# Layer 1 of a two-layer transformer kernel: a two-count search for the 64th largest score

### What does this kernel compute?

```python
scores = jnp.einsum('bhqd,bhkd->bhqk', q, k) / np.sqrt(DHEAD)        # 16 heads, 64 wide, float32
scores = jnp.where(causal_mask[None, None], NEG_INF, scores)
topk_vals, _ = jax.lax.top_k(scores, TOP_K)                          # TOP_K = 64
threshold = topk_vals[..., -1:]
scores = jnp.where(scores < threshold, NEG_INF, scores)
weights = jax.nn.softmax(scores, axis=-1)
out = jnp.einsum('bhqk,bhkd->bhqd', weights, v)
```

### Which lines change?

- **Two counts.** Count 0 is as before but at a trial for 63.5 keys (`AIM1` 127 for 111). POOL's `move` is two operations: step = balance * pull, trial 1 = step + base (the tables are made in `project_layer1`). Count 1 is at trial 1; its signs are kept in `side` (bf16, two head buffers). There is no trial 2, no power, no `tally` and no `find`.
- **Marks on either side.** POOL's `choose_side` (three operations) says for each row whether 64 or more keys lie above trial 1. `mark` is (score - centre) * sign, with centre 0 or twice the trial, so the 16 keys nearest the trial on the side where the 64th lies come out largest. The row is found where the count is at most 16 off on either side. `pick_sum` gives a key; two new DVE operations of 8 columns (`turn_key`, `put_key`) turn it back into a threshold. `do_again` is unchanged.
- **Sorts.** Tiles 2 to 7 are sorted in three runs for four quarters: three MAX8, and 24 candidates for 32.
- **Gates.** All eight tiles are gated by ACT, with tiles 7 and 6 last; DVE's `gate` is gone.
- **Sequences.** Every engine's section is a new list. A head's pieces now span sections -1 to 4 (before -1 to 3); `place` of head n-1 comes behind `choose_side` of head n on POOL; on DVE six of the eight marks of a head come a section ahead of most of its sorts; ACT's count 1 is spread over most of a section, between exponentials, gates and the next head's count 0. SP issues a head's value load with the later weighing.

The core of the diff:

```diff
-AIM1 = 111.0
+AIM1 = 127.0
+GAIN1 = 0.0128
...
-        FIRST, FINAL = 5, 6
-        COUNTS = 3
...
-        QUARTERS, NARROWEST = 4, 2
+        RUNS, NARROWEST = 3, 2
...
-        GATES = [0, 1, 2, 3, 5, 4]
+        GATES = [0, 1, 2, 3, 5, 4, 7, 6]
...
+        side = r.sb("side", [P, 2, PW], BF16)
...
+                def move(a):
...
+                    pool.wait_ge(seeded, a.m + 1)
+                    pool.wait_ge(tallied[0], a.m * TB + TB)
+                    after(did(pool.tensor_tensor(step1[:, :], balance[:, a.p, 0, :], pull[:, a.p, :], ALU.mult)))
+                    pool.tensor_tensor(trials[:, a.p, 1, :], step1[:, :], base[:, a.p, :], ALU.add).then_inc(moved, 1)
...
+                def choose_side(a):
...
+                    pool.wait_ge(tallied[1], a.m * TB + TB)
+                    wait(pool, cutoff_ready, a.m - 1)
+                    wait(pool, placed, a.m - 1)
+                    pool.wait_ge(moved, a.m + 1)
+                    after(did(pool.tensor_tensor(excess[:, a.p, :], wide[:, :], balance[:, a.p, 1, :], ALU.subtract)))
+                    after(did(pool.tensor_scalar(above2[:, a.p, :], excess[:, a.p, :], 0.0, 2.0, ALU.is_gt, ALU.mult)))
+                    pool.tensor_tensor(centre[:, a.p, :], above2[:, a.p, :], trials[:, a.p, 1, :], ALU.mult).then_inc(sided, 1)
...
+                    seed(late[-1])
+                    move(late[0])
+                    choose_side(late[0])
+                    place(late[1])
...
+                        if s == 0:
+                            act.wait_ge(moved, a.m + 1)
+                            wait(act, marked, (a.m - 1) * TB)
+                        out = side[:, a.p, cols(i)]
+                    act.activation(out, sc[:, a.slot, cols(i)], ACT.Sign, scale=-1.0, bias=trials[:, a.p, c, i:i + 1],
+                                   accum_out=balance[:, a.p, c, i:i + 1]).then_inc(tallied[c], 1)
...
+                    dve.wait_ge(sided, a.m + 1)
+                    dve.scalar_tensor_tensor(below[:, cols(i)], sc[:, a.slot, cols(i)], centre[:, a.p, i:i + 1],
+                                             side[:, a.p, cols(i)], ALU.subtract, ALU.mult).then_inc(marked, 1)
...
+                            for run in range(RUNS):
+                                m = did(dve.max(best[:, a.p, i, run, :],
+                                                below[:, lo + w * run // RUNS:lo + w * (run + 1) // RUNS]))
...
+    quantile = np.stack([point, -GAIN1 / 2 * slope, 3.0 + slope * (GAIN1 / 2) * (widths - AIM1)])
```

More of the change, by code:

```diff
@@ L1686, in section @@
                 def section(n, i4, h):
[L1687 to L1694, removed]
+                    late = heads(n, i4, h)
                     if is_at(n, 1):
@@ L1869, in _ @@
+                    choose_side(late[0])
+                    place(late[1])
+                    after(made[0])
                 sections(pool, section)
@@ new lines, in weights, with copy_out @@
+                def weights(a, x):
+                    if not a.there:
+                        return
+                    act.wait_ge(t_ready, a.m * TU + (x + 1))
+                    wait(act, pv_done, a.m * TU + (x - 1))
+                    act.activation(kT[:, (a.p + x) % 2, :], ps_t[:, (a.p + x) % 2, :], ACT.Exp).then_inc(t_read, 1)
+                def copy_out(a):
+                    if not a.there:
+                        return
+                    act.wait_ge(pv_done, a.m * TU + TU)
+                    wait(act, proj_ready, a.m * TB)
@@ new lines, in pick_sum, with pick_check @@
+                def pick_sum(a):
+                    if not a.there:
+                        return
+                    after(pace.get(a.m, 0))
+                    pace[a.m] = did(dve.tensor_reduce(key[:, :], picked[:, :, :], AX.X, ALU.add))
+                def pick_check(a):
+                    if not a.there:
+                        return
+                    after(max(pace.get(a.m, 0), weak.get(a.m, 0)))
+                    dve.tensor_tensor(verdict[:, :], key[:, :], least[:, :], ALU.is_lt).then_inc(verdict_ready, 1)
@@ new lines, in turn_key, with put_key @@
+                def turn_key(a):
+                    if not a.there:
+                        return
+                    after(pace.get(a.m, 0))
+                    pace[a.m] = did(dve.tensor_tensor(turned_key[:, :], key[:, :], turn_of[:, a.p, :], ALU.mult))
+                def put_key(a):
+                    if not a.there:
+                        return
+                    after(pace.get(a.m, 0))
+                    pace[a.m] = did(dve.tensor_tensor(thr[:, a.p, :], turned_key[:, :], centre[:, a.p, :], ALU.add))
@@ new lines, in section @@
+                    sort(late[2], 5, 2)
+                    mark(late[1], 6)
+                    sort(late[2], 5, 3)
+                    sort(late[1], 4, 0)
+                    pick(late[2])
+                    sort(late[1], 1, 2)
+                    sort(late[1], 7, 0)
+                    pick_sum(late[2])
+                    sort(late[1], 6, 0)
+                    turn_key(late[2])
+                    pick_check(late[2])
+                    sort(late[1], 2, 0)
+                    sort(late[1], 4, 1)
@@ new lines, in section @@
+                    put_key(late[2])
+                    flags(late[2])
+                    sort(late[1], 3, 0)
+                    sort(late[1], 6, 1)
+                    judge(late[2])
+                    cut_off(late[2])
+                    sort(late[1], 5, 0)
+                    keep_scores(late[-1], 0)
+                    sort(late[1], 5, 1)
+                    sort(late[1], 2, 1)
+                    shares(late[3], 0)
+                    sort(late[1], 7, 1)
+                    sort(late[1], 6, 2)
@@ L2243, in _ @@
+                    sort(late[1], 7, 3)
+                    sort(late[0], 1, 0)
+                    sort(late[1], 2, 2)
+                    keep_scores(late[-1], 7)
+                    mark(late[0], 5)
+                    after(made[0])
                 sections(dve, section, True)
```

889 lines of the change are left out of this document (370 added, 519 removed).

### What does the profiler show before the change?

The page is one execution under the profiler, slowest core; times in us unless marked ns, Lnnn a source line. Parts: engine busy times, 40 slices in busy tenths (PEclk is TensorE's granted clock), DMA queues, the critical chain, the costliest instruction groups (busy, mean ns, idle before and its releaser), DMA issues. The chain is left out here.

```text
span 1930.9 us, 34989 instructions
## 1 busy us (share of the span) xinstructions
PE 1596.7 (83%) x9488; PEld 948.5 (49%) x9488; DVE 1484.7 (77%) x4710; ACT 1286.3 (67%) x2849; POOL 733.2 (38%) x1659
## 2 busy tenths in 40 slices
PE   4799999898378879996688988988965568888867
PEld 2345554497244436663355555555543345555544
DVE  5688888422355678883889999999978779999974
ACT  4277777653133224335799999999975669999973
POOL 2156655255425300002444444444441323444430
PEclk7699999997599989998799999999997879999988
DMA  6411100123012200002010110110010100110000
GB/s 187 140 32 36 35 27 25 53 81 96 22 55 87 77 0 0 0 0 69 12 34 17 34 33 23 27 33 27 23 34 1 34 17 17 33 33 17 23 23 12
DMA packets 54218, 73.97 MB, mean 38 GB/s; under 512 B 11585, under 2 KB 29763, under 8 KB 54020
## 3 DMA queue, kind: packets, MB, share of 16 engines
q1 hardware_dynamic: 52037, 68.38, 11.9%
q0 software_dynamic: 2048, 4.20, 0.7%
HBM read 38.99 MB, written 25.03 MB: 33 GB/s over the span
## 5 line engine op out<-in xcount | busy, mean ns | idle before, releaser
L1886 ACT ACTIVATE a_trash<-a_sc,a_search 128x1024 bf16<-128x1024 f32 (+7 forms) x768 | 586.7, 769 | 66.8 <-POOL a_search L1822 30.5
L1636 PE MATMUL a_ps_s<-a_k,a_q 128*128 128x512 f32 (+3 forms) x768 | 312.3, 522 | 84.1 <-DVE a_sc L2101 77.7
L1670 PE MATMUL a_ps_o<-a_kT,a_v 128*65 128x512 f32 (+3 forms) x768 | 287.5, 498 | 54.0 <-ACT a_kT L1903 53.0
L1654 PE MATMUL a_ps_t<-g_ident,a_sc 128*128 128x128 f32 x1152 | 229.4, 285 | 20.1 <-ACT a_kT L1903 17.6
L2101 DVE TENSOR_SCALAR_CACHE_REDUCE a_sc<-a_ps_s,g_search 128x1024 f32<-128x1024 f32 (+7 forms) x256 | 208.0, 812 | 25.3 <-PE a_ps_s L1638 17.1
L1636 PEld LDWEIGHTS a_ps_s<-a_k,a_q 128*128 128x128 f32 x768 | 132.5, 197 | 180.7 <-issue 94.1
L751 DVE TENSOR_REDUCE a_top<-a_ps_row 128x1 f32<-128x512 f32 (+3 forms) x384 | 196.2, 553 | 25.6 <-PE a_ps_row L589 20.5
L1656 PE MATMUL a_ps_t<-a_minus,a_short 128*128 128x128 bf16 x1152 | 212.4, 222 | 0.0
L2061 DVE SCALAR_TENSOR_TENSOR a_below<-a_sc,a_found 128x768 f32<-128x768 f32 (+7 forms) x256 | 211.4, 836 | 1.1
L1654 PEld LDWEIGHTS a_ps_t<-g_ident,a_sc 128*128 128x128 f32 x1152 | 164.9, 143 | 92.1 <-ACT a_kT L1903 45.9
L715 ACT ACTIVATE a_prob<-a_ps_col 128x1024 f32<-128x1024 f32 (+7 forms) x256 | 159.3, 650 | 72.6 <-PE a_ps_col L602 68.7
(11 more groups left out here) (302 smaller groups left out, 3280.8 us busy)
## 6 DMA issues: line engine op xcount, KB each, us to landing
a_v<-g_v SPq DMA_DIRECT2D x32, 260.0 KB, 2.4
q1turned<-p_full SPq DMA_DIRECT2D x32, 256.0 KB, 2.0
a_q<-q1turned SPq DMA_DIRECT2D x32, 256.0 KB, 3.6
a_k<-k1turned SPq DMA_DIRECT2D x32, 256.0 KB, 4.0
stack<-p_parts SPq DMA_DIRECT2D x12, 256.0 KB, 3.7
stack<-ls_parts SPq DMA_DIRECT2D x12, 256.0 KB, 3.9
le_q<-stack SPq DMA_DIRECT2D x32, 96.0 KB, 2.1
le_k<-stack SPq DMA_DIRECT2D x32, 96.0 KB, 2.2
```

Of the source, the lines that this page charges most:

```text
L1636: pe.matmul(ps_s[:, j % 2, c:c + w], q[:, p, i * P:width], k[:, p, c:c + w], start=True, stop=True)
L1654: pe.matmul(out, columns(h, i)[:, c * P:(c + 1) * P], g.ident[:, :], is_transpose=True, start=True, stop=False)
L1670: m = pe.matmul(ps_o[0:VW1, lo // HALF, (lo % HALF) * P:CH], v[:, p, c, :], kT[:, u % 2, a * P:b * P], start=(c == 0), stop=(c == LAST[lo ...
L1886: act.activation(trash[:, u % 2, 0:(i + 1) * P], columns(h, i), ACT.Sign, scale=-1.0, bias=trials[:, p, c, i:i + 1], accum_out=balance[:, ...
```

### How fast was the old version?

| what | value |
|---|---|
| median of three runs | 1911.23 us (1908.96 to 1914.22) |
| profiled execution: its span, the one time that its page gives | 1930.9 us |
| PE busy, share of the span | 1596.7 us, 83% |
| DVE busy | 1484.7 us, 77% |
| ACT busy | 1286.3 us, 67% |
| POOL busy | 733.2 us, 38% |
| mean granted TensorE clock (1 is 2.4 GHz) | 0.923 |
| layer 1 attention, from the first kept score to the end | 885.0 to 1930.9 us |

### What was predicted before the run?

The prediction took a ring of waits through POOL and ACT, 28.72 us a head, as the bound. Savings of 84 (31 periods), 6 (ramp) and 65 (redone tiles), 155 us, from 1911.2 gave 1756 us, range 1736 to 1808.

### Faster or slower?

The edit saved 7.4% of the run time.

The changed kernel takes 1768.79 us in the median of four runs (1767.07 to 1774.32); the kernel before, run beside it, 1910.86. The ratio is 0.9265, with a 95% interval from 0.9246 to 0.9285: 142 us less. The forecast was 1756, with a range from 1736 to 1808, so the time lies inside the range and 13 us above the forecast (the middle of the range is 1772). The profiled execution spans 1765.3 us. That of before was some 21 us longer already ahead of the stage (its first score is kept at 885.0, that of after at 864.1); between the first kept score and the end the two differ by 144.7 us.

What follows compares the result with a forecast made beforehand.

Steps and rivals of the forecast that it cites:

- A ring: Before, per head: place, first_move, count 1, second_move, count 2, tally, find wait on each other in a loop; 28.72 us.
- An engine takes its place, DVE: After the change, DVE's own work sets the period: 25.5 us busy plus 0.5 idle a head.
- the rest of the ring: What stays of the loop after the change: move, count 1, choose_side and the head before's place; 24.9 us.
- Both rivals (PE, ACT's order): Period set by PE's handshakes, 27.0 or 27.7 us, chance 0.14; or by ACT's list order, 26.7 to 27, 0.08.
- 26.0 us a head: DVE's period in the steady stretch after the change, 2.7 us less than 28.72.
- ACT 22.9 us: ACT's work a head: 27.19 less 6.2 for one count, plus 1.97 for two gates.
- PE 25.5: PE's modelled busy time a head, in us, unchanged in work and closely below DVE's 26.0.
- The ramp, 6 us: First head's mark waits for one count less; 6 us saved, between 0 and 8.
- No redone tile: Worst row about 4 + 4.5 keys off against a window of 16, so do_again redoes no tile.
- the 65 us: Time returned if neither of the kernel before's two redone tiles recurs, 32.4 us each.
- 84 + 6 + 65: Predicted saving of 155 us: 31 periods at 2.7 us, the first head's ramp, and the two redone tiles.
- The rule weighed: Skill advises VectorE for relu-like work; by it, moving two gates to ACT loses 0.7 us a head, 22 over 31.

Runs made afterwards that it cites:

- after_gates_dve: Against the kernel after: gates of the 896 and 1024 column tiles go back from ScalarE to VectorE; 1809.6 us.
- after_keys_pool: Against the kernel after: count scale changed to -(1 + 2^-23), and the two operations turning the picked key into the threshold moved from VectorE to POOL; 1725.3 us.
- after_offgrid: Against the kernel after: both counts scale the score by -(1 + 2^-23), so a score equal to the trial has no sign of 0; 1736.2 us.
- after_runs4: Against the kernel after: sorts use four runs and 32 candidates instead of three and 24; 1778.0 us.
- the two offgrid runs: Count scale changed from -1.0 to -(1 + 2^-23) in the kernel after, 1736.2 us, and in the kernel before, 1845.1 us.

### Why was the prediction right, and where it was not?

- **A ring bounds the kernel before.** Shown: POOL's power and ACT's gates, put into it, are paid whole in the usual period. How much of the 3.5 us that the period lost is due to the dropped count and powers, and how much to the new sequences, no run separates.
- **An engine takes its place, DVE.** Shown by after_gates_dve and after_keys_pool. But I took the rest of the ring to be 24.9 us against 26.0, from a rough sum; another loop, cutoff to gates to count 1 to `choose_side` to marks, is 0.1 to 0.3 us below DVE, PE's 24.72 us are half a microsecond below the period, and ACT's list is 0.9 below. The runs with powers and matmuls show each of these three as a bound. Both rivals (PE, ACT's order) were therefore wrong by half a microsecond and by 0.9, closer than the prediction has them.
- **26.0 us a head** was 25.22. DVE's busy time came to 24.98 and not 25.5; its idle time to 0.24 and not 0.5. The mark kept its price, as taken (1275 ns at 1024 columns against 1278; all eight 6.1 us against 6.2). By the distances of starts the two gates took 1.26 us of DVE's list in before and 1.33 in after_gates_dve, for my 1.27; the period grew by 1.17 there, as the marks took 0.1 less. Six MAX8 gave 0.36 us instead of 0.33; the two key operations cost 0.22 to 0.28 instead of 0.18. The 24 candidates gave nothing against before (1.94 us for 1.92), where I had 0.16. The term that the sum lacked is in the small operations `shares`' reciprocals, `pick`, `pick_sum`, `pick_check` and `cut_off`: they last as long as before, to 10 ns, but the next instruction begins earlier, so that they take 0.92 us of the list for 1.38.
- **ACT 22.9 us** was 23.46, and its longest wait is the cutoff, as said. **PE 25.5** was 24.72 with the same matmuls; why its modelled busy time fell is open.
- **The ramp, 6 us**, was 4.5.
- **No redone tile: this step failed**, and with it the 65 us, of which 32.4 came. I had taken the two redone tiles of before for rows that fell out of the window of 16, and asked only whether the window of after is wide enough. It is: no row was lost to it in after_offgrid, and more candidates in after_runs4 changed nothing. What misses a row, by the two offgrid runs, is a score at the trial; the reading that fits is that its sign is 0, the count is off by one where ranks go by two, and no rank matches, but no trace shows the values. That can happen in either kernel, so the change had nothing in it that would end it. 108.5 + 4.5 + 32.4 stand against 84 + 6 + 65: a period better by 0.8 us, for the most part from a term that the sum did not have, made up for most of the tile. That the total came within 13 us was luck to this extent.
- **The rule weighed** (the Trainium skill, ScalarE: Activation LUTs, Rules for kernel authors): by it the two gates belong on VectorE. In the kernel after they belong on ScalarE, 41 us; in the kernel before, at the one place in ScalarE's list that was tried, the rule holds, 54 us. The operation is the same in both; what waits behind it isn't.

### What carries over to other kernels?

Price an edit by the loop that it stands in, and list the loops, with their lengths, before saying which engine is the bound: the same two gates gain in one kernel and lose in the other, and here four loops lay within a microsecond. A loop goes through an engine's own list too: whatever stands between an instruction that releases another engine and the one that waits for its answer is its slack. And where a count compares values with a trial of the same number format, ask what an equal value does; three of the 512 tiles of the two kernels were redone for a value at the trial, at 32.4 us each.

### What did the runs show of the hardware?

POOL and DVE held each other up. In after POOL's addition over 64 columns takes 1380 ns, and it stands beside DVE's mark of 1024 columns (timeline of both, one head):

```profile
1193.72 1.28 DVE L1965 SCALAR_TENSOR_TENSOR a_below<-a_sc,a_centre,a_side 128x1024 f32<-128x1024 f32 x1
...
1193.80 1.38 POOL L1787 TENSOR_TENSOR a_some<-a_hit 128x64 f32<-128x64 f32 x1
```

In after_gates_dve, where the mark begins later, the same addition is over before the mark begins and takes 317 ns (group on POOL):

```profile
L1789 POOL TENSOR_TENSOR a_some<-a_hit 128x64 f32<-128x64 f32 x8 | 2.5, 317 | 0.0
```

It goes the other way too, with POOL's `hit` operations beside the mark of 256 columns: 735 ns in after, where the first of them begins 0.06 us behind the mark, 530 in most heads of after_runs4, where it begins 0.15 us ahead, and 503 in after_gates_dve, where it is over by then. The Trainium skill (SBUF — State Buffer, Who interferes with whom) says that a VectorE instruction with two inputs in SBUF and a GpSimd instruction that reads SBUF contend, and that the order of issue decides which of them is blocked. The mark has two such inputs, and the long addition, which begins 0.08 us behind a mark and ends 0.2 us after it, agrees. The mark of 256 columns in after does not, by these starts: it is the longer one, though the `hit` begins behind it. So a later power moved a neighbour by 0.65 us that no count of its own duration would give.

A redone tile costs 32.4 us in either kernel (the mean of two in before). Not all of it is sorting. In after, DVE stands idle twice ahead of the first MAX8 (timeline):

```profile
1051.34 0.15 DVE L1941 CAST a_flag<-a_ps_t 1x8 int32<-1x8 f32 x1 [2.80 <-issue]
...
1057.58 1.09 DVE L1929 MAX8 a_again<-a_sc 128x8 f32<-128x896 f32 x1 [6.09 <-remote]
```

The first gap is that between the taken branch and the first instruction behind it. In the second, DVE loads the flags of tiles 0 to 6 into a register one by one and branches on each, in seven steps of 0.8 to 0.9 us. PE waits meanwhile, and its granted clock was 0.79 and 0.86 in the two periods against 1.00 beside them.
